# The experts' second product as products of 256 columns, with its halves added on VectorE

## What was changed

The two products of the high part of the gated rows, with the high and with the low weights, become one product of 256 columns, whose two halves land side by side in the bank; the product of the low part adds to the first half. The bank of y is thus full (512 columns instead of 256). ScalarE copies the second half of each tile, halved, to `y_rows`; VectorE then adds half of the first half. TensorE writes a bank that held y again only after VectorE's addition, and the transfer of the rows to DRAM waits for it too.

```diff
@@ -451,6 +451,7 @@
 
         half_steps, placed = half_step_places()
         S_AT, T_AT, U_AT = number_slots(half_steps, placed)
+        T_KEY = {at: key for key, at in T_AT.items()}
         S_RING, T_RING, U_RING = 4, 2, 2
 
         def s_bank(key):
@@ -484,6 +485,10 @@
 
             for k in range(Y_RING):
                 at_least(eng, f"y_rows_out{k}", 32 * ((pairs - k + Y_RING - 1) // Y_RING))
+
+        def y_parts(g):
+
+            return psum[:, t_bank(("y", g)), :].rearrange("p (j k n) -> p j k n", j=2, k=2)
 
         def gate_side(g, j):
 
@@ -670,7 +675,7 @@
                 for j in range(2):
                     tile_place(m, j)
                     if j == 0:
-                        t_was_read(sp, ("y", g))
+                        sp.wait_ge(sem("y_added"), g + 1)
                     sp.dma_start(rows_out[b % 2][tile_rows(j), :], y_rows[:, g % Y_RING, j, :]) \
                         .then_inc(sem(f"y_rows_out{g % Y_RING}"), 16)
 
@@ -843,6 +848,9 @@
 
             def t_is_free(key):
                 at_least(pe, "t_free", T_AT[key] - T_RING + 1)
+                before = T_KEY.get(T_AT[key] - T_RING)
+                if before is not None and before[0] == "y":
+                    pe.wait_ge(sem("y_added"), before[1] + 1)
 
             def u_is_free(key):
                 at_least(pe, "u_free", U_AT[key] - U_RING + 1)
@@ -1004,14 +1012,13 @@
                 u_was_read(pe, ("gated", g))
                 t_is_free(("y", g))
                 for j in range(2):
-                    o = psum[:, t_bank(("y", g)), j * P:(j + 1) * P]
+                    o = psum[:, t_bank(("y", g)), 2 * j * P:2 * (j + 1) * P]
+                    w = wd[:, g % W_RING, j, :].rearrange("p (k f n) -> p f k n", k=2, f=2)
                     for f in range(2):
                         hi, lo = (a[:, (2 * j + f) * P:(2 * j + f + 1) * P] for a in (hh_hi, hh_lo))
-                        w_h = wd[:, g % W_RING, j, f * P:(f + 1) * P]
-                        w_l = wd[:, g % W_RING, j, FF + f * P:FF + (f + 1) * P]
-                        T.matmul(o, hi, w_h, start=(f == 0), stop=False, skip_group_check=True)
-                        T.matmul(o, hi, w_l, start=False, stop=False, skip_group_check=True)
-                        mm = T.matmul(o, lo, w_h, start=False, stop=(f == 1), skip_group_check=True)
+                        T.matmul(o.rearrange("p (k n) -> p k n", k=2), hi, w[:, f], start=(f == 0), stop=False,
+                                 skip_group_check=True)
+                        mm = T.matmul(o[:, 0:P], lo, w[:, f, 0, :], start=False, stop=(f == 1), skip_group_check=True)
                 mm.then_inc(sem("t_full"), 1)
 
             def moe(b, hs):
@@ -1248,8 +1255,7 @@
             def copy_y(g):
                 t_is_full(act, ("y", g))
                 at_least(act, f"y_rows_out{g % Y_RING}", 32 * (g // Y_RING))
-                A.mul(y_rows[:, g % Y_RING, :, :].rearrange("p t c -> p (t c)"), psum[:, t_bank(("y", g)), 0:2 * P], 0.5) \
-                    .then_inc(sem("t_free"), 1)
+                A.mul(y_rows[:, g % Y_RING, :, :], y_parts(g)[:, :, 1, :], 0.5).then_inc(sem("t_free"), 1)
 
             def moe(b, hs):
                 m = hs // 2
@@ -1870,6 +1876,13 @@
                 step(V.scalar_tensor_tensor(opened, th, 1.0, psum[:, b:b + 2, 0:FF], ALU.add, ALU.mult))
                 V.tensor_tensor(gated, opened, psum[:, b:b + 2, FF:2 * FF], ALU.mult).then_inc(sem("u_free"), 2)
 
+            def add_y(g):
+
+                t_was_read(dve, ("y", g))
+                y = y_rows[:, g % Y_RING, :, :]
+                V.scalar_tensor_tensor(y, y_parts(g)[:, :, 0, :], 0.5, y, ALU.mult, ALU.add) \
+                    .then_inc(sem("y_added"), 1)
+
             def low_gated(g):
                 dve.wait_ge(sem("hh_hi_ready"), g + 1)
                 V.tensor_tensor(hh_lo, psum[:, u_bank(("gated", g)), :], hh_hi.bitcast(F32), ALU.subtract) \
@@ -1883,8 +1896,11 @@
                         low_rows(g)
                     if m > 0:
                         low_gated(g - 1)
-                elif m < PT:
-                    gate(g)
+                else:
+                    if m < PT:
+                        gate(g)
+                    if m > 0:
+                        add_y(g - 1)
 
             def place(it, p):
                 if (it, p) in half_steps:
```

## What the kernel has to compute

```python
for e in range(E):
    h = jax.nn.silu(x @ wg[e]) * (x @ wu[e])
    out = out + comb[..., e:e + 1] * (h @ wd[e])     # h: tokens x 256, wd[e]: 256 x 128
x = jnp.clip(res + h, -100.0, 100.0)
```

## The kernel as it stood

| what | value |
|---|---|
| median of 3 runs | 3069.18 us (3060.79 to 3075.42) |
| the profiled execution's own time | 3064.15 us |
| its span in the trace | 3061.9 us |
| TensorE busy | 2572.6 us (84%) |
| VectorE busy | 2390.9 us (78%) |
| ScalarE busy | 1958.0 us (64%) |
| GpSimd busy | 1882.3 us (61%) |

### Its profile

One profiled execution on the slowest core, in us unless ns is written; L12 is line 12 of the kernel. 1 busy time (PEld: TensorE's weight loads), 2 busy tenths in 40 slices (PEclk: granted clock), 3 DMA queues, 4 the chain that ended last, 5 costly groups with the idle time before them and its releaser, 6 DMA issues.

```text
span 3061.9 us, 66630 instructions
## 1 busy us (share of the span) xinstructions
PE 2572.6 (84%) x20342; PEld 2053.4 (67%) x20342; DVE 2390.9 (78%) x8455; ACT 1958.0 (64%) x6799; POOL 1882.3 (61%) x1701
## 2 busy tenths in 40 slices
PE   2268777889899988999899988999899989998872
PEld 2256555777677776777677766777677767776662
DVE  8888888888688877888778778777788878887453
ACT  2056666676677776777677766777667766776420
POOL 1146666555667777677667766666756666666334
PEclk7589999999999999999999999999999999999875
DMA  9612223565466645665466625553455524552684
GB/s 353 239 56 81 77 87 122 195 221 193 140 196 219 199 136 174 192 212 181 157 195 215 206 86 168 188 178 120 152 183 174 174 86 157 190 186 86 221 266 115
DMA packets 295871, 518.81 MB, mean 169 GB/s; under 512 B 40736, under 2 KB 166224, under 8 KB 295136
## 3 DMA queue, kind: packets, MB, share of 16 engines
q1 hardware_dynamic: 279136, 480.97, 46.8%
q0 software_dynamic: 16384, 33.59, 3.9%
HBM read 323.79 MB, written 106.73 MB: 141 GB/s over the span
## 4 chain that ended last, share of the span: by engine, by line
PE 35%; POOL 27%; DVE 15%; ACT 10%; issue 6%; DMA 4%; SPq 3%; POOLq 0%; DVEq 0%; ACTq 0%
POOL arena L1421 10%; PE psum L858 8%; POOL arena L1386 5%; POOL rows_in L1412 5%; PE psum L879 5%; ACT arena L1156 5%; PE psum L832 5%; DMA arena<-arena 3%; PE psum L938 2%; POOL arena L1436 2%; PE psum L881 2%; PE psum L918 1%; PE psum L998 1%; DVE arena L1735 1%; POOL arena L1400 1%
## 5 line engine op out<-in xcount | busy, mean ns | idle before, releaser
L1156 ACT ACTIVATE arena<-arena 128x128 f32<-128x128 f32 (+1 forms) x2048 | 902.3, 446 | 60.2 <-DVE arena L1756 60.2
L1421 POOL TENSOR_TENSOR arena<-arena 128x512 f32<-128x512 f32 (+1 forms) x512 | 746.4, 1477 | 182.4 <-DVE arena L1762 182.1
L1436 POOL TENSOR_TENSOR arena<-arena 128x512 f32<-128x512 f32 x320 | 403.1, 1286 | 518.7 <-DMA arena<-arena 518.5
L1165 ACT COPY arena<-psum 128x512 f32<-128x512 f32 x768 | 432.3, 589 | 380.7 <-PE psum L858 380.1
L858 PE MATMUL psum<-arena 128*128 128x128 f32 x3072 | 465.5, 288 | 117.2 <-POOL arena L1421 100.0
L832 PE MATMUL psum<-arena 64*128 64x128 f32 (+1 forms) x4096 | 472.3, 357 | 56.8 <-DVE arena L1756 43.1
L858 PEld LDWEIGHTS psum<-arena 128*128 128x128 f32 x3072 | 356.9, 147 | 216.4 <-POOL arena L1421 135.2
L1735 DVE TENSOR_TENSOR arena<-psum,arena 128x512 f32<-128x512 f32 x640 | 398.8, 682 | 90.4 <-PE psum L920 89.7
L1756 DVE CUSTOM_DVE_ANT_0 arena<-psum,arena 128x256 f32<-128x256 f32 x1024 | 430.0, 420 | 0.0
L1156 ACT ACTIVATION_READ_ACCUMULATOR arena<-arena 128x1 f32 x2048 | 390.9, 191 | 0.0
L832 PEld LDWEIGHTS psum<-arena 64*128 64x128 f32 x4096 | 302.0, 194 | 116.7 <-issue 62.0
(11 more groups left out here) (209 smaller groups left out, 5462.4 us busy)
## 6 DMA issues: line engine op xcount, KB each, us to landing
gu<-gu_kept SPq DMA_DIRECT2D x320, 512.0 KB
wd<-wd_kept SPq DMA_DIRECT2D x320, 256.0 KB
arena<-arena SPq DMA_DIRECT2D x128, 384.0 KB, 3.2
arena<-arena SPq DMA_DIRECT2D x128, 256.0 KB
arena<-rows_in SPq DMA_DIRECT2D x320, 64.0 KB
rows_out<-arena SPq DMA_DIRECT2D x320, 64.0 KB
rows_in<-arena SPq DMA_DIRECT2D x34, 512.0 KB, 7.2
rows_out<-arena SPq DMA_DIRECT2D x34, 512.0 KB, 13.6
```

What stands on the lines that cost most here:

```text
L1156: ins = A.activation(a, a, ACT.Exp, bias=negmax[:, q, k:k + 1], scale=-1.0, accum_out=rowsum[:, q, k:k + 1])
L1165: A.copy(turned[:, 4 * P * i:4 * P * (i + 1)], psum[:, t_bank(key), :]).then_inc(sem("t_free"), 1)
L1421: ins = G.tensor_tensor(a, a, r[:, :, t:t + 1].broadcast_to([P, 4, P * (t + 1)]), ALU.mult)
L1436: G.tensor_tensor(keys_and_queries(it, u), keys_and_queries(it, u), turned_part[:, u, :], ALU.add) \
```

## Expected

No engine was taken to bound the main loop alone (chain: TensorE 35%, GpSimd 27%, VectorE 15%). Hold +58 us, saving 37 us, addition +10 us made about +31 us at most, taken as +22 us: 3091 us, range 3045 to 3135 us.

## On the chip

Slower: a run takes 5.0% more time than it did.

The changed kernel takes 3220.62 us (median, 3217.6 to 3221.73), beside 3067.77 us before: a ratio of 1.0497, 95% interval 1.0476 to 1.0519. The profiled execution's span is 3215.4 us instead of 3061.9 us.

What follows compares the result with a forecast made beforehand.

Steps and rivals of the forecast that it cites:

- The direction: Whole kernel: slower by over 0.5% given chance 0.53, within 0.5% 0.25, faster by over 0.5% 0.22.
- the mechanism: VectorE instead of ScalarE frees y's bank, behind its two gating operations, so TensorE arrives 1.1 us later at place 6.
- the hold was charged at place 6 only: Place 6, main loop: TensorE 1.1 us later in each of about 53 iterations, +58 us where it leads.
- the other 107 pairs: Pairs outside the roughly 53 delayed iterations: each saves 0.35 us on TensorE, 37 us.
- The sum: Hold +58 us, saving of 37 us, VectorE's addition +10 us: about +31 us at most, taken as +22 us.
- part of the stall falls where TensorE would have waited anyway: TensorE's stall in the main loop: partly hidden in existing waits, so +22 us was taken instead of +31 us.
- The saving of the products: Second product on TensorE: 1.29 us becomes 0.94 us, 0.35 us less per pair, 56 us over 160 pairs.
- The other side of the forecast: VectorE usually ahead, bank free in time: two thirds of TensorE's 56 us come through, 10 us paid back, about 3042 us.
- VectorE's addition: One more 128x256 operation from PSUM per pair, 0.40 us, 64 us in all; at 15% of the chain +10 us.
- The rule that 15% of the chain bounds VectorE's part: Main loop: an engine's gain or cost counts only where it leads; VectorE's 64 us at 15% gives +10 us.

## Review

### Why the prediction was wrong

**The outcome.** The main cause is that the change puts TensorE's next PSUM bank behind VectorE. Before, ScalarE's copy freed the bank of y; in the change TensorE may write it again only when VectorE has added, behind all that VectorE has in front. With everything of the change kept but the bank freed by ScalarE's copy, the kernel took 3075.9 us instead of 3220.6 us, so the hold explains 145 of the 153 us: 80 us of it are idle time of TensorE, 62 us are the same products running longer at a lower granted clock (between the spans, 142 us). The hold put alone on the kernel before cost 124 us (3190.2 us). What remains of the change is small: with its products alone, with no addition and no hold, the kernel took 12 us less than before (3054.4 us), and VectorE's additions with ScalarE's wider copy took 22 us.

**The direction was right, and the mechanism as far as it went.** It was forecast that TensorE would wait for the bank where it turns probabilities, and that this costs more than the shorter products save: slower, at 3091 us with a range up to 3135 us. It was 3220.6 us.

**The step that failed: the hold was charged at place 6 only.** The prediction read one iteration, found the wait at place 6, put TensorE's arrival 1.1 us later in each of about 53 iterations (58 us), and let the other 107 pairs save 0.35 us each. But most iterations have a second such place: place 1, where the experts' work stands between the first and the second group of scores. At place 1 the waits were 47, of 1.82 us, 85.5 us; at place 6 they were 37, of 1.45 us, 53.5 us, near the 58 us of the forecast, though fewer and longer than it said. The trace of the kernel before had it. TensorE there turns eight blocks of probabilities, the second four in y's bank; its timeline:

```profile
858.63 1.09 PE L858 MATMUL psum<-arena 128*128 128x128 f32 x8 [1.55 <-POOL arena L1421]
```

VectorE's timeline at that moment:

```profile
854.17 4.55 DVE L1726 SCALAR_TENSOR_TENSOR arena<-arena 128x128 f32<-128x128 f32 x4
858.76 0.32 DVE L1730 TENSOR_SCALAR arena<-arena 128x256 f32<-128x256 f32 x1
859.00 0.67 DVE L1870 SCALAR_TENSOR_TENSOR arena<-arena,psum 128x512 f32<-128x512 f32 x1
859.77 0.69 DVE L1871 TENSOR_TENSOR arena<-arena,psum 128x512 f32<-128x512 f32 x1
```

The second four start at about 859.1; VectorE's gating ends at 860.46, and the addition would follow. VectorE is late because it first takes the experts' rows back into x (L1726, 4.55 us). What that line is held up by shows on GpSimd:

```profile
855.58 3.00 POOL L1421 TENSOR_TENSOR arena<-arena 128x512 f32<-128x512 f32 x2
```

One operation of L1726 can take 0.29 us, but 105 of the 192 took over 0.5 us, and each of these ended 0.15 us behind the end of a GpSimd operation. How early VectorE would be without GpSimd beside it was not tried. A saving was booked where the larger loss lay.

**The step that was missing: the clock.** The sum had no term for it. Around the end of a wait at place 1 (from 0.9 us before it to 1.8 us behind it) the granted clock fell in 35 of 47 cases from 2.4 to 1.2 GHz, and between 540 and 2840 us the changed kernel spent 273 us at the lower level, the kernel before 133 us. The price shows between two kernels of the same instructions, in which the addition stands ahead of the gating at place 1 alone or at place 6 alone: 3118.2 and 3201.3 us. Of 79.6 us between their spans 63.7 us are longer busy time of TensorE, 15.9 us idle time. So a wait at place 1 costs its own length, and the slower instructions behind it come on top: 63.6 us less waiting there gave 102 us. At place 6, where the waits bring no lower clock, 41.5 us less waiting (53.5 to 12.0 us) gave only 19 us (3220.6 less 3201.3 us), as the forecast had it that part of the stall falls where TensorE would have waited anyway. That the clock falls because of the waits is shown by these two kernels as far as it goes: with the waits of place 1 cut from about 1.85 us to 0.51 us, all stretches that began at them are gone. TensorE's wait for GpSimd just ahead (0.68 us) stayed in that kernel, so it alone does not do it. In the kernel before with the hold alone it was mostly 0.25 us and the wait for the bank 1.58 us, and the clock still fell at 22 of 46 waits. How much each of the two adds was not tried apart. The Trainium skill (TensorE: Matmul & The Clock Gate, A second HAM failure mode: psum-queue depth-cycling) tells of this: short idle times between groups of products, as they move through PSUM banks, let the clock swing between its two levels. The trace agrees: in one iteration of the changed kernel TensorE stood 0.68 us for GpSimd and 1.90 us for the bank, and 1.7 us later the clock was at its lower level.

**The saving of the products.** 0.35 us a pair, 56 us, was predicted; it was 0.42 us in the timeline (1.29 to 0.87 us) and 64 us of busy time. The forecast took 0.13 us for each product of 256 columns from a group of six; in turn with products of 128 columns all eight come 0.11 us apart. Yet the kernel gained 12 us from them alone, as TensorE's waits for GpSimd's scaled probabilities and for ScalarE's scaled rows grew by 43 us. The other side of the forecast, 3042 us with two thirds of the saving let through, was too hopeful even without a hold.

**VectorE's addition.** 64 us of work at VectorE's share of the chain, 10 us, was predicted. Busy time was 66.6 us. With the bank freed by ScalarE, the additions read both halves from SBUF (94.2 us busy) and came to 22 us together with ScalarE's wider copy: twice the forecast term, but small beside the hold. What the additions cost in the changed kernel itself was not tried apart.

**The rule that 15% of the chain bounds VectorE's part.** The forecast priced VectorE's additional work by its share of the chain before. It failed with the hold, which makes a new chain: VectorE 23%, TensorE 44%, GpSimd 10% instead of 27%.

### What to carry to other kernels

When a change gives a buffer a second reader on another engine, list every place where the buffer is waited for, and at each read what that engine has queued in front of the release; one iteration at one place is not enough. Look also at what stretches the queue in front: here operations that take 0.3 us alone took up to 2 us beside GpSimd's. Then keep the release short: let the engine that was in time copy all of it out, or put the releasing operation ahead of the long ones where others do not wait for those. And charge a new wait of TensorE more than its length where it comes close behind another one, as the clock may fall with it; where TensorE already waits for others, a shorter product is worth far less than its own time, here 12 of 64 us.

### What the runs showed of the hardware that was not expected

A wait of TensorE of 1.9 us, behind one of 0.68 us and 0.66 us of work between, is the typical case in the changed kernel behind the scores (place 1), and 35 of the 47 waits there had a stretch at 1.2 GHz begin at them. With mostly 1.58 us behind 0.25 us, in the kernel before with the hold alone, 22 of 46 had one; with mostly 0.51 us behind 0.68 us, in the kernel with the addition ahead of the gating there alone, none of 43, and with the addition ahead of the gating everywhere 2 of 45. None of the 37 waits of 1.45 us behind the query/key product (place 6), behind unbroken work, had one. Between the two kernels with the addition ahead at one place each, 172 us more at the lower level over the span (539 less 368 us) came with 63.7 us more busy time of TensorE for the same instructions.

VectorE's addition of a 128x256 half in PSUM to one in SBUF took 416 ns on the mean, and never over 425 ns. With both halves in SBUF it took 589 ns on the mean, but most took the same 420 ns: 46 of the 160 took 0.46 to 1.65 us, and every one of the 46 ended 0.28 us behind the end of a GpSimd operation. Of the 160 additions with one half in PSUM 146 also ran beside a GpSimd operation, and none was held up. In these two kernels it was the form with both operands in SBUF that GpSimd delayed.

Four products of 256 columns with four of 128 between them followed each other in 0.87 us, twelve of 128 columns in 1.29 us, 0.11 us each in both, with the same number of columns in all: in this mix the number of products counted, not that of columns.
